# Value columns and three magnitude and score columns as one 131-column product

## The diff under test

The three columns' weights get a place right behind the value weights, in a new tile `wvg` of 131 columns for each half of the contraction. `keys_values` then makes value and extra columns with one product in each place, and the readers of bank 6 take them at a stride of 131. The query and key weights are loaded as before, the value weights with a load of their own.

```diff
-        wg3 = sb("wg3", [P, KD, 3])
+        wvg = sb("wvg", [P, KD, HID1 + 3])
+        wg3 = wvg[:, :, HID1:HID1 + 3]
...
-        wqkv1 = sb("wqkv1", [P, KD, 3 * HID1])
+        wqkv1 = sb("wqkv1", [P, KD, 2 * HID1])
...
-                put(wqkv1[:, :, :], a["L1_mix_W_qkv"].rearrange("(k p) d -> p k d", p=P))
+                put(wqkv1[:, :, :], a["L1_mix_W_qkv"][:, 0:2 * HID1].rearrange("(k p) d -> p k d", p=P))
+                put(wvg[:, :, 0:HID1], a["L1_mix_W_qkv"][:, 2 * HID1:3 * HID1].rearrange("(k p) d -> p k d", p=P))
...
-        KV_EXT = TP + 2 * HID1
+        VG = HID1 + 3
+        vg = ps[6][0:T, TP:TP + 2 * VG].rearrange("p (u d) -> p u d", u=2)
...
                     for u in range(2):
                         for k in range(KD):
-                            pe.matmul(ps[6][0:T, TP + u * HID1:TP + u * HID1 + HID1],
-                                      x2T[:, k, u * T:u * T + T], wqkv1[:, k, 2 * HID1:3 * HID1],
-                                      start=(k == 0), stop=(k == KD - 1))
-                    for u in range(2):
-                        for k in range(KD):
-                            last = pe.matmul(ps[6][0:T, KV_EXT + 3 * u:KV_EXT + 3 * u + 3],
-                                             x2T[:, k, u * T:u * T + T], wg3[:, k, :],
+                            last = pe.matmul(ps[6][0:T, TP + u * VG:TP + u * VG + VG],
+                                             x2T[:, k, u * T:u * T + T], wvg[:, k, :],
                                              start=(k == 0), stop=(k == KD - 1))
                     last.then_inc(b_kv, 1)
...
-                    act.copy(v_all[:, bass.ds(p * 2, 2), :],
-                             ps[6][0:T, TP:TP + 2 * HID1].rearrange("p (u d) -> p u d", u=2)).then_inc(b_kc, 1)
+                    act.copy(v_all[:, bass.ds(p * 2, 2), :], vg[:, :, 0:HID1]).then_inc(b_kc, 1)
...
-                    dve.tensor_tensor(ext[:, :, :], ps[6][0:T, KV_EXT:KV_EXT + 6].rearrange("p (u c) -> p u c", u=2),
+                    dve.tensor_tensor(ext[:, :, :], vg[:, :, HID1:VG],
                                       mid(c3[:, :], 2), ALU.add).then_inc(b_ext, 1)
```

## What the kernel has to compute

```python
xn = _layernorm(x, axis=-1)                    # (6250, 256)
# attention of layer 1
qkv = xn @ W_qkv                               # (256, 3*128): queries, keys, values
# message passing of layer 1
h_raw = xn @ W.T + b
h_mag = sigmoid(xn @ mag_w.T + mag_b) * 1.5    # one column
h = h_raw / max(norm(h_raw), 1e-12) * h_mag
scores = h[src] @ a_s + h[tgt] @ a_t           # two columns, once W is folded into a_s and a_t
```

## Where the time went without the edit

| what | value |
|---|---|
| median of 3 runs | 3459.6 us (3456.61 to 3462.55) |
| time of the profiled execution | 3456.96 us, its span 3454.8 us |
| TensorE busy | 3094.5 us, 90% of the span |
| VectorE, ScalarE, GpSimd busy | 58%, 31%, 55% |
| TensorE busy from 980 to 1500 us | 511.13 of 520 us, at a granted clock of 1.00 |
| gathers of the first stage (GpSimd, L728), 900 | 947.7 us busy, 270.5 us idle before them, mostly issue |

### One profiled run, no edit

The page is one execution under the profiler, slowest core; times in us unless marked ns, Lnnn a source line. Parts: engine busy times, 40 slices in busy tenths (PEclk is TensorE's granted clock), DMA queues, the critical chain, the costliest instruction groups (busy, mean ns, idle before and its releaser), DMA issues. The chain is left out here.

```text
span 3454.8 us, 51369 instructions
## 1 busy us (share of the span) xinstructions
PE 3094.5 (90%) x14393; PEld 2543.9 (74%) x14393; DVE 2019.3 (58%) x5949; ACT 1064.7 (31%) x2171; POOL 1913.9 (55%) x2093
## 2 busy tenths in 40 slices
PE   1788549999999999999999968799999999999998
PEld 1344328888788887888878857588888888888887
DVE  2677546565565655656556333566665666666664
ACT  0455203333333333333333321132322323323222
POOL 0122457566565665656656103776766766766760
PEclk7899869999999999999999985899999999999999
DMA  4222333333333333333333113444444444444430
GB/s 149 64 71 69 119 93 108 104 106 109 101 109 104 106 109 101 109 103 106 109 100 109 41 58 87 119 125 112 111 115 109 115 116 117 110 115 116 112 104 9
DMA packets 221504, 349.69 MB, mean 101 GB/s; under 512 B 61647, under 2 KB 163481, under 8 KB 221462
## 3 DMA queue, kind: packets, MB, share of 16 engines
q0 software_dynamic: 86400, 236.97, 24.5%
q1 hardware_dynamic: 135061, 112.22, 11.2%
HBM read 297.80 MB, written 51.25 MB: 101 GB/s over the span
## 5 line engine op out<-in xcount | busy, mean ns | idle before, releaser
L728 POOL DMA_INDIRECT ring<-xtab,idx x900 | 947.7, 1053 | 270.5 <-issue 270.1
L1550 POOL DMA_INDIRECT ring<-htab,idx x900 | 855.9, 951 | 274.2 <-issue 273.6
L1257 ACT ACTIVATE h<-ps,bn 128x250 f32<-128x250 f32 x800 | 401.8, 557 | 930.5 <-PE ps L1062 746.1
L1906 PE MATMUL ps<-ring,kT_all 128*125 128x257 f32 x1800 | 441.7, 408 | 35.9 <-DVE kT_all L2096 35.9
L1906 PEld LDWEIGHTS ps<-ring,kT_all 128*125 128x125 f32 x1800 | 362.9, 203 | 110.8 <-DVE kT_all L2096 46.1
L1062 PE MATMUL ps<-h,W 128*128 128x250 f32 x1600 | 372.6, 375 | 18.1 <-ACT h L1257 18.1
L1190 PE MATMUL ps<-Wo,h 128*125 128x256 f32 x1600 | 380.4, 381 | 3.8 <-ACT h L1257 1.2
L1062 PE MATMUL ps<-uT,W 128*128 128x250 f32 x1600 | 379.1, 379 | 1.8 <-ACT h L1257 1.8
L1969 PE MATMUL ps<-W,h 128*125 128x256 f32 x1600 | 377.2, 381 | 2.0 <-ACT h L2037 2.0
L1950 PE MATMUL ps<-uT,W 128*128 128x250 f32 x1600 | 367.1, 374 | 0.0
L2037 ACT ACTIVATE h<-ps,cols 128x250 f32<-128x250 f32 x400 | 163.1, 467 | 605.2 <-PE ps L1950 604.8
(11 more groups left out here) (322 smaller groups left out, 3497.9 us busy)
## 6 DMA issues: line engine op xcount, KB each, us to landing
ring<-xtab,idx POOLq DMA_INDIRECT x900, 2.8
ring<-htab,idx POOLq DMA_INDIRECT x900
htab<-hrow SPq DMA_DIRECT2D x25, 252.0 KB
nslow_d<-zeros SPq DMA_DIRECT2D x25, 250.0 KB
xin<-in_x SPq DMA_DIRECT2D x50, 125.0 KB
xtab<-ring SPq DMA_DIRECT2D x50, 125.0 KB
xnT_d<-xT SPq DMA_DIRECT2D x50, 125.0 KB, 3.6
base<-nslow_d SPq DMA_DIRECT2D x25, 250.0 KB
```

The costliest lines, as they stand in the source:

```text
L728: pool.indirect_dma_start(ring16[:, u, c, 0:2 * D], None, xtab, bass.IndirectOffsetOnAxis(ap=idx[:, u, c:c + 1], axis=0)).then_inc(b_rows[ ...
L1257: act.activation(target[:, m, :], ps[bank][:, m * D:m * D + TP], ACT.Relu, bias=bn[:, layer, 1, 2 * e + m:2 * e + m + 1], scale=bn[:, laye ...
L1550: pool.indirect_dma_start(ring[:, u, c, :], None, htab, bass.IndirectOffsetOnAxis(ap=idx[:, u, c:c + 1], axis=0)).then_inc(c_rows[u], 16)
L1906: last = pe.matmul(ps[u][0:T, 0:D + 1], big[:, u, c, :], ring[:, u, c, 0:D + 1], start=(c == 0), stop=(c == CH - 1))
```

## Forecast, written ahead of the run

TensorE was taken to bound the kernel where the change acts. Saving 0.77 us a pair over 25 pairs, 19.3 us, gave 3440.3 from 3459.6 us; setup load and returning waits, perhaps 1 us together, stood against it: 3441 us, range 3435 to 3448.

## Timing with the edit

Faster: a run takes 0.5% less time than it did.

The changed kernel takes 3442.7 us (median of 5 runs, 3441.69 to 3444.44) against 3459.6 us (5 runs). The ratio is 0.995, with a 95% interval from 0.9939 to 0.9961. That is 16.9 us less between the medians, and 13.5 to 21.1 us by the interval. The profiled execution took 3442.73 us, its span 3440.6 us.

What follows compares the result with a forecast made beforehand.

Steps and rivals of the forecast that it cites:

- The cause: 200 weight loads and matmul instructions less on an engine that sets the pace: TensorE, 500 to 2080 us: it bounds the kernel; removing eight loads and products a pair saves time on its own order.
- the gathers have time to spare: Indirect gathers of the 25 pairs: 48.7 us of work and issue against 60.9 us a pair, so 12 us of slack.
- A product of 3 columns costs almost as much as one of 128, because of its own load.: Value and extra products on TensorE: eight of 3 columns take 0.79 us, eight of 128 take 0.87; each loads 125 columns.
- 0.77 us a pair, 19.3 us in all.: TensorE, 25 pairs: net saving from removing eight narrow products and widening the other eight, 3459.6 to 3440.3 us.
- 131 columns cost 0.02 us a pair more than 128.: Eight value products on TensorE: widening each by 3 columns, at 0.85 ns a column, costs about 0.02 us a pair.
- half the rate at an odd stride: Rival, joint products: 131 columns take 218 instead of 109 ns, adding 21.8 us, about 3462 us; no separate chance given.
- One more load in the setup, under 1 us.: Setup: one more weight load, with shorter pieces, costs under 1 us.
- a setup held by larger loads: Setup: the basis for estimating the added weight load at under 1 us.
- Some of the saved time returns as waits, together perhaps 1 us.: TensorE: some saving returns as wait for ScalarE or the router's weights; perhaps 1 us together with the setup load.

## Review

### Why the prediction was right, and which terms were off

The forecast was 3441 us, 3435 to 3448, and faster; 3442.7 us was measured.

- **The cause: 200 weight loads and matmul instructions less on an engine that sets the pace.** With the product of 131 columns cut into 128 and 3 again, and everything else of the change kept, the kernel took 3458.9 us against 3457.6 us of the kernel before (ratio 1.0004, 0.9995 to 1.0014), and the stretch from the keys to the transposes took 2.51 us as before; the change had brought it to 1.74 us. The gain is the number of products, not the layout. This step held. So did the step that the gathers have time to spare: TensorE waited for one of them only once in this stage, 6.9 us before and after.
- **"A product of 3 columns costs almost as much as one of 128, because of its own load."** The first half is right. With the narrow products done twice, eight more instructions cost 0.87 us a pair, the same as the 0.87 us that the block of 128 columns takes; eight with 64 columns cost 0.87 to 0.88 us. The load is shown as a part of the price only. With 32 or 64 stationary columns in place of 125, the same eight cost 0.54 and 0.75 us, so at least 0.33 of the 0.87 us goes with the stationary columns, and what the other 0.54 us is stays open. The Trainium skill states in "TensorE: Matmul & The Clock Gate", section "LDWEIGHTS (loading the stationary operand)", that a load's time goes with its columns, P / 1.2 ns. By that a load of 125 columns is an estimated 104 ns, near the 109 ns from start to start in these runs, and one of 32 an estimated 27 ns, where an added instruction cost 68 ns. The recorded loads take 189, 138 and 113 ns for 125, 64 and 32 columns: they fall by 0.84 and 0.78 ns a column, close to the 0.83 ns that the page's formula gives, but stand some 85 ns above it. Here the measurement decides.
- **0.77 us a pair, 19.3 us in all.** The starts of the blocks of 128 and of 3 columns gave 0.77, and the changed kernel has exactly that between the keys and the transposes (2.51 to 1.74 us). Another 0.03 us appears behind the transposes, and the stage's 24 periods became 19.4 us shorter, 0.81 each, so the whole term is about 20 us. Adding eight narrow instructions cost more, 0.87 us a pair, than taking eight away gave. The block of 3 columns reads 0.79 to 0.80 us from its start to the next where it stands behind the block of 128, and 0.87 us behind another full block of 3.
- **"131 columns cost 0.02 us a pair more than 128."** The block takes 0.90 instead of 0.87 us, 0.03 us more. The feared rival, half the rate at an odd stride, would have shown as 0.87 us more.
- **"One more load in the setup, under 1 us."** This term was probably mis-sized. The setup's first transposes wait for the last row of the list of loads. With nothing but the load split, that row was issued at 19.90 instead of 18.65 us and the transposes started at 31.40 instead of 30.40. Over all profiles, the three kernels with two loads of these weights reach the first keys at 584.5 us on average, the five with one at 582.2: about 2.3 us more, though only 0.7 us between the profiles of the kernel before and the changed one. The reason given, a setup held by larger loads, is neither shown nor ruled out: the last row took 11.2 to 11.9 us from issue to use in all eight, beside a load of 2048 KB.
- **"Some of the saved time returns as waits, together perhaps 1 us."** It did not: TensorE's wait for ScalarE's activations went from 19.9 to 20.1 us, that for the router's logits from 4.2 to 4.0 us, and that for the extra columns stayed at 1.0 us.

With these terms the sum is about -20 + 2.3 = -17.7 us, near the measured -16.9, whose interval of 13.5 to 21.1 us can't tell it from the forecast's. A saving under-read by 0.7 us and a load under-read by perhaps over 1 us pull in opposite directions, so that the total came within 2 us is in part luck. The two profiles show how much else moves: their spans differ by only 14.2 us, which is 19.4 less in the stage's 24 periods, 0.7 more ahead of them and 4.5 more behind. From the last keys to the end of the span the kernel before took 1411.8 us and the changed one 1416.3, and six variants of them took 1412.5 to 1417.9 us, with nothing changed there beyond the last pair's products. The kernel before is the shortest of the eight there; why is open.

### What to carry to other kernels

On a TensorE that sets the pace, count products by their stationary loads: here a product of 3 columns that shares its stationary operand with one of 128 cost 0.03 us a pair once its columns were put beside the other's, and nearly as much as the one of 128 while it stood alone. Price a change by how much a whole stretch grows or shrinks, up to the start of unchanged work, and check it over all periods of the stage: the same eight narrow instructions read 0.79 or 0.87 us by their own start and the next, depending on what ran ahead of them. And in a setup that waits for the last of a list of loads, one load more in the list delays that last one.

### What was not expected of the hardware

- Eight added float32 instructions with 125 stationary columns cost 0.87 to 0.88 us with 3 or 64 columns streaming (109 ns each); the block of 128 columns takes the same 0.87 us from its start to the next, and that of 131 takes 0.90.
- With 3 streaming columns, the price of eight added instructions is 0.54, 0.75 and 0.87 us for 32, 64 and 125 stationary columns. Their weight loads are recorded with medians of 113, 138 and 189 ns.
- Behind the block of 128 columns, the second narrow instruction starts 0.02 to 0.03 us after the first, where all others of the block are 0.11 us apart.
- With the load of the query, key and value weights split in two, the setup's matmuls on zeros start between 90.4 and 92.6 us instead of 88.9 to 89.2, a shift of more than the 0.711 us that the added load's issue took in the changed kernel.
